# Slots of a visit copied in the visit's own turn, and a gather wait moved from turn g - 1 to turn g - 2

**Profiler page.** How to read it: one execution, slowest core, us unless ns; L and a number is a source line. 1 busy time by engine, 2 the same in 40 slices (tenths; PEclk the granted TensorE clock), 3 DMA queues, 4 the chain that set the end, 5 groups by cost and what they waited for, 6 DMA issues and landing times. The chain is left out here.

```text
span 4685.0 us, 57763 instructions
## 1 busy us (share of the span) xinstructions
PE 3120.4 (67%) x21063; PEld 1746.5 (37%) x21063; DVE 2952.1 (63%) x4699; ACT 2626.3 (56%) x2951; POOL 2994.2 (64%) x3134
## 2 busy tenths in 40 slices
PE   1755556555555565555555677878787787669998
PEld 0222222222222232221112244434444444269997
DVE  6877777777777777765556555555555555544444
ACT  1866666666666666666666666666666665610000
POOL 7577777777777777777777767666676766700000
PEclk8666666666667666665555788888888888679998
DMA  2322323332323223332322455554545555267774
GB/s 64 104 90 92 98 84 96 99 98 87 93 92 98 87 92 99 99 96 91 98 91 83 155 197 179 183 200 169 204 171 197 179 185 198 71 192 240 241 240 171
DMA packets 222923, 632.86 MB, mean 135 GB/s; under 512 B 102523, under 2 KB 157493, under 8 KB 190261
## 3 DMA queue, kind: packets, MB, share of 16 engines
q1 hardware_dynamic: 122639, 577.75, 33.6%
q0 software_dynamic: 100000, 51.40, 7.4%
HBM read 368.92 MB, written 260.00 MB: 134 GB/s over the span
## 5 line engine op out<-in xcount | busy, mean ns | idle before, releaser
L176 POOL DMA_INDIRECT rows<-in_x,src_t x3125 | 2992.5, 958 | 1098.6 <-issue 937.4
L827 ACT ACTIVATE big<-built 128x1000 fp8e4<-128x1000 f32 x2000 | 2270.4, 1187 | 510.4 <-PE built L983 505.8
L983 PE MATMUL built<-key_hot,x_wide 100*128 100x500 bf16 x4000 | 1563.3, 496 | 1225.0 <-ACT big L827 1168.2
L156 DVE TENSOR_TENSOR key_hot<-iota_ps,hk_g 100x4000 bf16<-100x4000 f16 x500 | 1115.6, 2231 | 0.0
L983 PEld LDWEIGHTS built<-key_hot,x_wide 100*128 100x128 bf16 x4000 | 319.3, 109 | 2061.7 <-ACT big L827 1548.2
L516 DVE TENSOR_TENSOR sum_ps<-sum_ps,rows 128x416 f32<-128x416 f32 x250 | 145.8, 583 | 973.8 <-DMA rows<-in_x,src_t 874.4
L941 PE MATMUL wave_bank<-ids,x_wide 128*97 128x480 fp8e4 x2240 | 582.4, 405 | 211.7 <-DVE slots_v L603 211.7
L156 DVE TENSOR_TENSOR x_wide<-iota_ps,hk_g 100x1024 bf16<-100x1024 f16 x500 | 343.7, 687 | 214.0 <-PE built L983 199.3
L941 PEld LDWEIGHTS wave_bank<-ids,x_wide 128*97 128x97 bf16 x2240 | 306.6, 139 | 457.8 <-issue 305.2
L1288 PE MATMUL applied<-counts,x_wide 128*128 128x160 fp8e4 x5780 | 447.7, 234 | 25.6 <-issue 22.9
L156 DVE TENSOR_TENSOR x_wide<-iota_ps,ids 128x1664 bf16<-128x1664 f16 x500 | 424.4, 891 | 0.0
(11 more groups left out here) (169 smaller groups left out, 1371.8 us busy)
## 6 DMA issues: line engine op xcount, KB each, us to landing
stash<-big SPq DMA_DIRECT2D x125, 2000.0 KB
ids<-stash SPq DMA_DIRECT2D x120, 1120.0 KB, 8.4
counts<-stash SPq DMA_DIRECT2D x125, 880.0 KB, 4.7
rows<-in_x,src_t POOLq DMA_INDIRECT x3125
edge_t<-in_edge_attr SPq DMA_DIRECT2D x61, 800.0 KB
counts<-stash SPq DMA_DIRECT2D x5, 1120.0 KB, 7.2
table<-x_wide SPq DMA_DIRECT2D x24, 96.0 KB
big<-in_dst SPq DMA_DIRECT2D x1, 1562.5 KB
```

The costliest lines, as they stand in the source:

```text
L156: return ve.tensor_tensor(out.rearrange("p n (w t) -> p n w t", t=2), row[0:p, 0:w].rearrange("p (w t) -> p w t", t=2).unsqueeze(1).to_bro ...
L176: gp.indirect_dma_start(rows_d[:, j, :], None, nodes, bass.IndirectOffsetOnAxis(ap=src_d[:, j:j + 1].bitcast(U32), axis=0),).then_inc(s, 16)
L827: sc.activation(stage[:, g % 2, :, m0:m0 + 2 * SPAN].rearrange("p c (b d) -> p b c d", b=2), built[n % 2][:, :, 0:KEYS].rearrange("p b (c ...
L983: last = te.matmul(built[n % 2][:, b, 0:KEYS], b_hot[:, r, t, :], key_hot[:, r, t, :], start=True, stop=True)
```

**Old kernel.**

| what | before |
| --- | --- |
| median of three runs | 4686.15 us |
| the profiled execution: time, span | 4686.8 us, 4685.0 us |
| mean granted TensorE clock | 0.736 |
| PE busy | 3120.4 us (67%) |
| DVE busy | 2952.1 us (63%) |
| ACT busy | 2626.3 us (56%) |
| POOL busy | 2994.2 us (64%) |
| POOL gathers, L176 | 3125, 958 ns each; idle before them 1098.6 us, of it 937.4 "issue" |

**Reference program.**

```python
m = relu(x[src] + edge_attr)                       # layer 0: one message per edge
neigh = segment_sum(m, dst, num_segments=N)
x = layernorm(x + (1.0 + eps[0]) * x + neigh)

out_deg = clip(segment_sum(ones, src), 1.0)        # layer 1
in_deg = clip(segment_sum(ones, dst), 1.0)
h = x * rsqrt(out_deg)[:, None]
agg = segment_sum(h[src], dst) * rsqrt(in_deg)[:, None]
x = layernorm(x + agg)
```

**Patch.**

`visited` copies the slots of visit w in turn T_VISIT + w, after chunk 0 of the next turn's build, where it did so in turn T_VISIT + w + 1 after chunk 1. GpSimd's wait ahead of group g's gathers is for the sums of turn g - 2 (from g = 6 on), where it was for those of turn g - 1 (from g = 5 on).

```diff
                             def visited(q):
 
-                                w = g - 1 - T_VISIT
-                                if q != 1 or not 0 <= w < NV // VG:
+                                w = g - T_VISIT
+                                if q != 4 or not 0 <= w < NV // VG:
                                     return
                                 ve.wait_ge(z_vfold, w + 1)
                                 for i in range(VG):
...
                                     gp.wait_ge(z_sum[1], g - 3)
                                     gp.sem_inc(s_mark, 1)
-                                if g >= 5:
-
-                                    gp.wait_ge(z_agg, g - 1)
+                                if g >= 6:
+
+                                    gp.wait_ge(z_agg, g - 2)
                                     gp.sem_inc(s_mark, 1)
                                 gathers(gp, 0, J, x[:, :], rows[:, slot, :, :], src_t[:, slot, :], z_rows[slot])
```

**Effect.** New time over old: 0.9704, so faster.

The changed kernel takes 4548.31 us (median of 8 runs, 4547.24 to 4549.83) against 4688.42 us for the kernel before on the same chip: ratio 0.9704, 95% interval 0.9693 to 0.9714. That is 140.1 us less. The forecast was 4542 us (4530 to 4575), 144 us less.

A forecast was written before the change was run, and what follows sets the result against it. The prediction took GpSimd's gathers, 31.2 us a group, to bound the kernel where the change acts. 25.9 + 120.7 = 146.6 us off, a few us given back: 4686.15 - 144 = 4542 us, range 4530 to 4575.

The forecast's parts named there:

- The gathers bound the kernel in these stretches: In the two stretches where the change acts, GpSimd's 25 gathers, one per 1.25 us, set 31.2 us a group.
- The start: Group 5's gathers wait 25.86 us for the sums of turn 4; the change takes off this wait, 25.9 us.
- The visit turns: In the visit turns GpSimd's wait for the sums, 120.7 us in 39 turns, goes away.
- given back at the ends: A few us of the 146.6 us gain are lost at the ends, leaving 144 us.
- The loop over two turns: Gathers, rows' use, sums, then group after next: about 67 us for two turns, 33.7 each against 31.2; afterwards 22.5 each.
- the step that gave the early copy a part in the result: Copying slots in the visit's own turn removes TensorE's wait, 170.5 us in 32 turns, keeping its turn below 31.2 us.
- VectorE's turn: VectorE idles 7.05 of 34.49 us in a visit turn, so its work fills 27.4 us and fits into 31.2.
- The feared way to the other side: VectorE, waiting for slot sums, late by 8 us or more: visit turns 35.7 us, about 4730 us; chance of slower 0.03.

**Why the prediction was right.**

**The main cause.** GpSimd's gathers are the floor of layer 0 (the least time that a turn can take): 25 a turn, one per 1.25 us, 31.2 us. Before, a wait for the sums of the turn just before put idle time between the groups of gathers: 26 us ahead of group 5 and about 3 us in each of some 40 visit turns. Moving that wait back by one turn removes all of it. With the wait moved alone, and the slots copied late as before, the kernel took 4548.8 us, the same as the whole change (4548.3), against 4686.4. GpSimd's idle time before its gathers fell from 1098.6 to 961.3 us, by 137.3 us; its last gather starts 137.7 us earlier and the span is 138.6 us shorter.

**"The gathers bound the kernel in these stretches" held.** With one gather in 25 left out, the changed kernel took 4395.4 us, 152.9 us less, where 125 gathers are 156 us; a visit turn went to 30.0 us.

**The start, forecast as 25.9 us, held.** With only the wait of group 5 put back into the changed kernel it took 4574.8 us, 26.5 us more than the 4548.3 us of the whole change. The other engines' turns there took 24.8 to 25.6 us with rows at hand, against the 31.2 us of the gathers, so such a wait could pass for harmless; but behind it the gathers run back to back to the end of layer 0, and no later slack takes it up.

**The visit turns, forecast as 120.7 us, came to about 112.** The whole change with the wait of group 5 put back took 111.6 us less than the kernel before (4574.8 against 4686.4). The mis-sized term is the total of the waits, 120.7 us in 39: each wait in it also holds the 0.30 us that stands between any two gathers and stays, 11.7 us in all. The total also misses one wait, of 3.35 us ahead of the gather at 3183.82 us, which the profile puts down to "issue". Without the usual gaps the waits of the visit turns come to 112.0 us and the one ahead of group 5 to 25.6 us: 137.6 us, beside 137.3 us measured as the fall of GpSimd's idle time. The forecast took off only 2.6 us, from 146.6 to 144, as given back at the ends, which names another reason. The time forecast, 4542 us, was 6.3 us too low: 4.0 us for the gain (144.1 against 140.1) and 2.3 us because the kernel before, measured beside the change, took 4688.4 us and not 4686.15.

**The loop over two turns was read rightly.** From a group's gathers to the use of its rows, to the sums of that turn, and then to the gathers of the group after next went about 67 us for two turns, where 25 gathers a turn are 62.4. There are two ways to break it, and both worked: waiting for a turn earlier, or shortening the loop. With the early copy alone (slots copied in the visit's own turn, the wait left as it was) the kernel took 4576.3 us, 110 us less than before, for the loop then came to 31.4 us a turn where GpSimd waited at all, and its waits for sums in the visits fell from 120.7 to 4.9 us. The forecast counted on the first way alone; it did not see that in the visit turns the early copy alone would do nearly the same.

**What failed is the step that gave the early copy a part in the result**: that it was needed to keep the engines' own turn below 31.2 us. With the late copy and the moved wait TensorE still stood 119.2 us in 34 turns for the slots, the turn's own chain was 30.8 us, and the time was the same. The margin was 0.4 us, so the step was wrong but not by far. The copy pays only once something else is faster: with one gather in 25 left out and the wait moved, the late copy took 4410.7 us and the early one 4395.4 (0.9412 and 0.938 of the kernel before), as the late copy's visit turns stayed at 30.7 us where the early copy's went to 30.0. The two edits overlap: 137.6 us and 110.1 us alone, 140.1 us together against its own runs of before, and the moved wait leaves nothing for the other.

**VectorE's turn was mis-sized, and it did not matter.** The prediction took VectorE's wait for rows, 7.05 us, off a turn of 34.49 us, and read the remaining 27.4 us as what the turn needs. With the wait moved and the late copy, the turns that found their rows at hand took 30.8 us: between 2800 and 3900 us VectorE's waits for ScalarE, ahead of adding the rows, were 104.5 us, where the kernel before had 26.8. Time that an engine waits for the last of several inputs is not time that the turn can lose, since another input may be nearly as late.

**The feared way to the other side did not come.** VectorE might have been late for the rows because it waited for the slot sums. It waited 10.7 us for them in 26 of the 35 visit turns between 2700 and 3800 us, 1.0 us at most, and had 224.8 us of waiting for rows in those turns.

The ends of the gathers in the trace are not the arrival of their rows: in the kernel before, a group's last gather ended at 3079.84 us and VectorE, waiting for its rows, used them 5.7 us later, at 3085.54 us. The Trainium skill, "Perfetto Trace Analysis", section "DMA Instruction — SWDGE (GPSIMD)", says that the profiler's end of such an instruction is the end of descriptor generation and not of the data's movement. By that rule the 0.94 us of each gather, 23.5 of a group's 31.2 us, are GpSimd's own work on descriptors. The trace fits that: the pace was 1.25 us both where the DMA share was 0.30 and where it was 0.58. What fills the 0.30 us between two gathers, the profile does not show.

**What to carry to other kernels.**

Find the engine whose work per turn is the floor, and look for every wait that opens idle time on it; a single early one counts in full if the engine never idles again. A semaphore wait "for the turn before" closes a loop over several stages: add up its legs and divide by the turns that it spans, and compare with the floor. Letting the wait reach one turn further back and shortening a leg do the same thing, so their gains do not add. Take the usual gap between instructions off a total of waits before calling it the gain. And do not take an engine's turn less its longest wait for the time that the turn needs.

**What the runs showed of the hardware.**

- The pace of indirect gathers of 128 rows was 0.94 us each and 0.30 us between, with the core's DMA engines moving 97 GB/s or 202 GB/s in all (642 gathers in 800 us and 481 in 600 us, 1.25 us each). An exception is the start: between 27 and 93 us, 13 of the gathers took 2.1 to 6.4 us each, in the kernel before and after alike. Why was not tested.
- The time from the end of a group's last gather to the use of its rows, with VectorE waiting for them, was not fixed: 1.5 us near 262 us of the kernel before (a last gather that began 24 x 1.25 us after 230.84 us), 5.7 us in its visit turn near 3080 us, 3.8 us near the same time with the early copy alone. The core's DMA engines moved 16 GB/s (260 to 264 us), 292 GB/s (3080 to 3086 us) and 160 GB/s (3080 to 3084 us) in these stretches. That the load makes the difference was not tested.
